# Row maxima of attention: in the turn of their projections, turned by a DMA transpose instead of identity products

**Trace summary.** The page is one execution under the profiler, slowest core; times in us unless marked ns, Lnnn a source line. Parts: engine busy times, 40 slices in busy tenths (PEclk is TensorE's granted clock), DMA queues, the critical chain, the costliest instruction groups (busy, mean ns, idle before and its releaser), DMA issues. The chain is left out here.

```text
span 987.0 us, 33603 instructions
## 1 busy us (share of the span) xinstructions
PE 869.8 (88%) x12904; PEld 610.0 (62%) x12904; DVE 783.7 (79%) x2498; ACT 673.9 (68%) x1183; POOL 745.9 (76%) x685
## 2 busy tenths in 40 slices
PE   5789999999998879899987998999999976998894
PEld 3456676676676656666654666767767654665663
DVE  6899898888889867776655889988888886965563
ACT  6688888879877736555555877787877763555552
POOL 6789999999988836666544999878888873666662
PEclk9999999999999979999998999999999997999997
DMA  5212232232142211122111021211222222121222
GB/s 155 69 32 66 35 77 67 35 72 40 34 108 46 29 40 44 54 44 87 39 28 54 13 35 35 34 35 34 35 46 34 46 34 51 42 44 44 86 64 83
DMA packets 88703, 50.57 MB, mean 51 GB/s; under 512 B 72162, under 2 KB 78050, under 8 KB 88548
## 3 DMA queue, kind: packets, MB, share of 16 engines
q1 hardware_dynamic: 81312, 35.29, 16.5%
q0 software_dynamic: 5888, 12.07, 4.7%
q10 hardware_dynamic: 1348, 1.05, 0.3%
HBM read 22.44 MB, written 9.18 MB: 32 GB/s over the span
## 5 line engine op out<-in xcount | busy, mean ns | idle before, releaser
L818 POOL TENSOR_TENSOR arena<-arena 128x1024 f16<-128x1024 f32 x190 | 351.1, 1848 | 64.4 <-ACT arena L1014 53.7
L1339 DVE CUSTOM_DVE_ANT_0 arena<-ps,mask_qk 128x512 bf16<-128x512 f32 (+3 forms) x512 | 224.8, 486 | 43.7 <-PE ps L1885 43.1
L1006 ACT ACTIVATE arena<-ps,lift 128x1024 f32<-128x1024 f32 (+1 forms) x192 | 186.7, 973 | 68.6 <-PE ps L1931 63.7
L1921 PE MATMUL ps<-arena 64*128 64x512 f16 (+3 forms) x1536 | 148.6, 299 | 14.6 <-ACT arena L1006 11.7
L869 POOL DMA_INDIRECT arena<-x_rows,arena x92 | 93.0, 1011 | 83.9 <-PE ps L2127 34.9
L1954 PE MATMUL ps<-arena 128*128 128x65 f16 x1280 | 130.8, 195 | 9.5 <-DVE XTl L1220 4.0
L1954 PEld LDWEIGHTS ps<-arena 128*128 128x128 f16 x1280 | 116.6, 97 | 21.9 <-DVE XTl L1220 4.5
L1955 PE MATMUL ps<-arena 128*128 128x64 f16 x1280 | 130.0, 193 | 0.0
L1956 PE MATMUL ps<-arena 128*128 128x65 f16 x1280 | 129.6, 193 | 0.0
L877 POOL DMA_INDIRECT y_rows<-arena x92 | 91.3, 992 | 49.6 <-ACT arena L1169 27.1
L1955 PEld LDWEIGHTS ps<-arena 128*128 128x128 f16 x1280 | 117.7, 99 | 0.3 <-issue 0.3
(11 more groups left out here) (286 smaller groups left out, 2698.8 us busy)
## 6 DMA issues: line engine op xcount, KB each, us to landing
stage<-in_L_ffn_W SPq DMA_DIRECT2D x4, 1024.0 KB, 5.8
arena<-y_rows SPq DMA_DIRECT2D x14, 256.0 KB, 3.4
x_rows<-XN SPq DMA_DIRECT2D x8, 256.0 KB, 2.5
arena<-x_rows,arena POOLq DMA_INDIRECT x92
y_rows<-arena POOLq DMA_INDIRECT x92
stage<-in_L_attn_Wkv SPq DMA_DIRECT2D x2, 512.0 KB, 6.4
T<-arena SPq DMA_TRANSPOSE x64
X<-in_L_attn_tokens SPq DMA_DIRECT2D x3, 256.0 KB, 5.2
```

Of the source, the lines that this page charges most:

```text
L818: g.tensor_tensor(PL[:, b, :, cols], P32[:, :, cols], PH[:, b, :, cols], ALU.subtract).then_inc(s_pl, 1)
L1006: a_.activation(P32[:, :, UNIT_AT[u]:UNIT_AT[u] + UNIT_W[u]], ps[:, 4:6, 0:UNIT_W[u]], ACT.Exp, bias=lift[:]).then_inc(s_ex_p, 1)
L1339: v_.tensor_tensor_reduce(masked[:, x, 0:w], ps[:, 2 + x, at:at + w], mask_qk[:, CH - w:CH], 1.0, NEG, ALU.add, ALU.max, accum_out=MX[:, i ...
L1921: mm(ps[:, 4 + x, at:at + w], keys, queries, start=(n_ == 0 and part == 0), stop=False)
```

**Starting point.**

| what | value |
|---|---|
| time, median of 3 runs (lowest to highest) | 987.08 us (986.99 to 987.52) |
| the profiled execution: its own time, its span | 988.81 us, 987.0 us |
| TensorE (PE) busy | 869.8 us, 88% of the span |
| VectorE (DVE) busy | 783.7 us, 79% |
| GpSimd (POOL) busy | 745.9 us, 76% |
| ScalarE (ACT) busy | 673.9 us, 68% |
| TensorE's mean granted clock | 0.977 of full speed |

**Computes.**

```python
q, k, v = (reshape(q) * scale, reshape(k), reshape(v))
sim = jnp.einsum('bhid,bhjd->bhij', q, k)
causal = jnp.triu(jnp.ones((n, n), dtype=bool), k=1)
sim = jnp.where(causal, mask_value, sim)
sim = sim - jax.lax.stop_gradient(jnp.max(sim, axis=-1, keepdims=True))
attn = jax.nn.softmax(sim, axis=-1)
out = jnp.einsum('bhij,bhjd->bhid', attn, v)
```

```python
x = x + 0.5 * _L0_ffn_ref(_layernorm(x, axis=-1), ...)
x = x + _L0_attn_ref(_layernorm(x, axis=-1), ...)
x = x + 0.5 * _L0_ffn_ref(_layernorm(x, axis=-1), ...)
x = x + 0.5 * _L1_ffn_ref(_layernorm(x, axis=-1), ...)
x = x + _L1_attn_ref(_layernorm(x, axis=-1), ...)
x = x + 0.5 * _L1_ffn_ref(_layernorm(x, axis=-1), ...)
```

**Modification.** The maxima of an item are taken in the turn in which it is projected, one turn earlier (`LAGS`). The calls move within the turn on TensorE and VectorE: each third of the maxima now stands after a part of the scores or behind the outputs. VectorE's reduction writes its unused full result over the products in PSUM instead of to a tile in SBUF. The maxima lie in two buffers (`MX`), and the SP queue issues a DMA transpose from `MX` to `NM` in place of the four products and ScalarE's copy; the sign moves into `sel` and `tri`. The projections of the second layer's first item stay within the expert stage, and its maxima stand alone between that stage and the layer.

```diff
@@ -180,13 +180,12 @@
         NM = carve([2, CH], F16)
-        MX = carve([TPB, 2, DH], F16)
+        MX = carve([2, TPB, 2, DH], F16)
         O32 = carve([TPB, 2, DH], F32)
...
         osc = carve([2, 2, TPB], F32)
-        masked = carve([2, CH], BF16)
         MX_DONE = (0, 2, 6, 8)
@@ -502,7 +501,7 @@
-        LAGS = (0, 1, 2, 3, 4, 5)
+        LAGS = (0, 0, 2, 3, 4, 5)
         TURNS = ITEMS + LAGS[-1]
@@ -614,6 +613,18 @@
                 def body(t):
+                    if 1 <= t <= ITEMS:
+                        m = t - 1
+                        j = base + m
+                        sp.wait_ge(s_mx_red, 8 * (j + 1))
+                        if j == 0:
+                            sp.wait_ge(s_mx_set, 3)
+                        else:
+                            sp.wait_ge(s_nm_in, 16 * j)
+                        if m >= 2:
+                            sp.wait_ge(s_st_ps, 3 * (j - 2) + 3)
+                        sp.dma_start_transpose(NM[:, m & 1].rearrange("p (i q) -> p i q", i=TPB),
+                                               MX[:, m & 1].rearrange("p i x d -> p (i x d)")).then_inc(s_nm_in, 16)
                     o = items(t)[4]
@@ -732,17 +743,17 @@
                 step(g.memset(sel[:], 0.0))
-                step(g.memset(sel[0:1], 1.0))
-                step(g.memset(sel[DH:DH + 1], 1.0))
-                g.memset(lift[:], EXP_LIFT)
+                step(g.memset(sel[0:1], -1.0))
+                step(g.memset(sel[DH:DH + 1], -1.0))
                 step(g.memset(mask_qk[:], 0.0))
...
                                      compare_op=ALU.is_ge, fill=NEG, base=0, channel_multiplier=1))
+                g.memset(lift[:], EXP_LIFT).then_inc(s_mask_set, 1)
...
-                g.memset(tri[:], BIG)
-                step(g.memset(tri_2, BIG))
+                g.memset(tri[:], -BIG)
+                step(g.memset(tri_2, -BIG))
                 for j, c in enumerate(TRI_AT):
@@ -750,18 +761,18 @@
                 step(g.tensor_copy(tri[DH:P], tri_2[DH:P]))
-                step(g.memset(tri[0:1], 1.0))
-                g.memset(tri[DH:DH + 1], 1.0).then_inc(s_tri_set, 1)
+                step(g.memset(tri[0:1], -1.0))
+                g.memset(tri[DH:DH + 1], -1.0).then_inc(s_tri_set, 1)
                 pool.wait_ge(s_tri_set, 1)
...
-                rows = MX[:, :, :, 1:DH - 1]
+                rows = MX.rearrange("p b i x d -> p (b i) x d")[:, :, :, 1:DH - 1]
                 pool.wait_ge(s_att_set, 1)
...
                         pool.wait_ge(s_mx_set, n_)
-                    g.affine_select(out=rows, in_=rows, pattern=[[0, TPB], [0, 2], [1, DH - 2]],
+                    g.affine_select(out=rows, in_=rows, pattern=[[0, 2 * TPB], [0, 2], [1, DH - 2]],
                                     compare_op=ALU.not_equal, fill=BIG, base=c, channel_multiplier=-1
@@ -1047,13 +1058,6 @@
-                    def minus_max():
-                        j = base + m
-                        act.wait_ge(s_nm_ps, j + 1)
-                        if m >= 2:
-                            act.wait_ge(s_st_ps, 3 * (j - 2) + 3)
-                        a_.activation(NM[:, m & 1], ps[:, 2, :], ACT.Copy, scale=-1.0).then_inc(s_nm_sb, 1)
-
                     kind, n, c = fill(a, t)[:3]
@@ -1083,8 +1087,6 @@
                         p_high_last(2)
-                    if m is not None:
-                        minus_max()
                     if t - 1 in STATS[a]:
@@ -1316,7 +1318,7 @@
-            def attention(a, turns=range(TURNS)):
+            def attention(a, turns=range(TURNS), projections_too=True, maxima_too=True):
                 base = a * ITEMS
@@ -1327,18 +1329,16 @@
                         dve.wait_ge(s_mx_ps, 3 * j + u + 1)
-                        if u == 0 and m >= 1:
-                            dve.wait_ge(s_nm_ps, j)
-                        n_ = 8 * j + MX_DONE[u]
+                        if j == 0 and u == 0:
+                            dve.wait_ge(s_mask_set, 1)
+                        if u == 0 and j >= 2:
+                            dve.wait_ge(s_nm_in, 16 * (j - 1))
                         for i, at in MAX_UNITS[u]:
...
                             for x in range(2):
-                                n_ += 1
-                                if n_ >= 3:
-                                    dve.wait_ge(s_mx_red, n_ - 2)
-                                v_.tensor_tensor_reduce(masked[:, x, 0:w], ps[:, 2 + x, at:at + w],
+                                v_.tensor_tensor_reduce(ps[:, 2 + x, at:at + w], ps[:, 2 + x, at:at + w],
                                                         mask_qk[:, CH - w:CH], 1.0, NEG, ALU.add, ALU.max,
-                                                        accum_out=MX[:, i, x, 0:1]).then_inc(s_mx_red, 1)
+                                                        accum_out=MX[:, m & 1, i, x, 0:1]).then_inc(s_mx_red, 1)
@@ -1406,13 +1406,11 @@
                     kind, n, c = fill(a, t)[:3]
-                    if m is not None:
-                        maxima(0)
-                    if p is not None:
+                    if p is not None and projections_too:
                         q_low()
                         k_low()
-                    if m is not None:
-                        maxima(1)
+                    if m is not None and maxima_too:
+                        maxima(0)
                     if t == ITEMS + 3:
@@ -1424,8 +1422,8 @@
                         ranks_half(a, 0)
-                    if m is not None:
-                        maxima(2)
+                    if m is not None and maxima_too:
+                        maxima(1)
                     if kind == "turn":
@@ -1453,6 +1451,8 @@
                         places_half(a, 0, 1)
+                    if m is not None and maxima_too:
+                        maxima(2)
                     if a == 0 and t == 0:
@@ -1665,7 +1665,7 @@
                     if t == 44:
-                        attention(1, range(1))
+                        attention(1, range(1), maxima_too=False)
                 else:
@@ -1703,6 +1703,7 @@
             moe(0)
+            attention(1, range(1), projections_too=False)
             attention(1, range(1, TURNS - 1))
@@ -1875,9 +1876,7 @@
                             pe.wait_ge(s_k_hi, j + 1)
-                            if m >= 1:
-                                pe.wait_ge(s_nm_sb, j)
-                        else:
+                        if j or u:
                             pe.wait_ge(s_mx_red, 8 * j + MX_DONE[u])
@@ -1887,20 +1886,10 @@
-                    def max_rows():
-
-                        pe.wait_ge(s_mx_red, 8 * (base + m) + 8)
-                        if m == 0:
-                            pe.wait_ge(s_mx_set, 3)
-                        for i in range(TPB):
-                            ins_ = mm(ps[:, 2, i * P:(i + 1) * P], MX[:, i].rearrange("p x d -> p (x d)"), identh[:],
-                                      start=True, stop=True)
-                        ins_.then_inc(s_nm_ps, 1)
-
                     def scores(u):
...
                         if u == 0:
-                            pe.wait_ge(s_nm_sb, j + 1)
+                            pe.wait_ge(s_nm_in, 16 * (j + 1))
                             if a == 1 and s == 0:
@@ -1973,30 +1962,27 @@
                         scores(0)
-                    if m is not None:
-                        maxima(0)
-                    if p is not None:
+                    if p is not None and projections_too:
                         project_q()
...
                         scores(1)
-                    if m is not None:
-                        maxima(1)
+                    if m is not None and maxima_too:
+                        maxima(0)
                     if z is not None:
                         project_out()
-                    if p is not None:
+                    if p is not None and projections_too:
                         project_v()
...
                         scores(2)
-                    if m is not None:
-                        maxima(2)
+                    if m is not None and maxima_too:
+                        maxima(1)
                     if v is not None:
                         outputs(0)
-                    if m is not None:
-                        max_rows()
-                    if v is not None:
                         outputs(1)
+                    if m is not None and maxima_too:
+                        maxima(2)
                     if t == ITEMS:
```

More of the change, by code:

```diff
@@ L325, in macaron_block @@
         s_mx_set = sem("mx_set")
+        s_mask_set = sem("mask_set")
         s_mx_ps = sem("mx_ps")
         s_mx_red = sem("mx_red")
-        s_nm_ps = sem("nm_ps")
-        s_nm_sb = sem("nm_sb")
+        s_nm_in = sem("nm_in")
         s_st_ps = sem("st_ps")
```

**Effect.** The edit cost 3.1% of the run time.

The changed kernel takes 1018.15 us (median of 8 runs, 1015.8 to 1022.13) against 987.65 us (8 runs): a ratio of 1.0311, 95% interval 1.0288 to 1.0334. It is 30 us slower, where 12 us faster was forecast.

The account below looks back on a forecast made before the run. TensorE was taken to bound the second layer's turns, with GpSimd as full in the first. Savings of 11, 4 and 4 us less 4 us added gave 15 us, shaded to 12: 975 us, in 958 to 993.

Parts of the forecast that it names:

- 0.35 us saved in every turn of the second layer: Second attention layer: removing four products saves 0.25 us of TensorE stream and 0.1 us of wait per turn, 11 us over 32.
- 4 us saved in the first layer: First attention layer: GpSimd's unchanged work allows about a third of the second layer's saving, 4 us.
- 4 us more saved in first and last turns: Layers' first and last turns: waits before the removed products beyond those already counted, of 27.3 us in all, save 4 us.
- 4 us for the maxima that run alone before the second layer: Between first expert stage and second attention layer: the first item's maxima run alone, adding about 4 us.
- The transpose stays off the path: Transpose replacing the four products: it has about a turn to land, so its latency should add nothing.
- ScalarE's copy counts nothing: ScalarE's negating copy, which waited 47.7 us for the products, leaves an engine with slack, so its removal saves nothing.
- The other side: VectorE may idle while ScalarE begins the query's high part; 64 turns 0.2 us longer give 1000 us; slower overall: 0.23.

**Why the prediction was wrong.**

A time 12 us shorter was forecast and one 30 us longer was measured. The prediction counted one saving, 0.35 us for the removed products and the wait ahead of them, in every turn, and it put at nothing what the new order of calls would make TensorE wait for in turns that have work of other blocks fitted in. That is the step that failed, and the main cause of the 30 us is there: the order of VectorE's list in these turns. VectorE must read a PSUM bank before TensorE's second output product may write it. The change put four reductions ahead of that reading in place of two shorter ones, and their products come, as those of the two did, only after the third part of the scores. Over the whole trace TensorE's waits ahead of the product with the values grew from 9.5 to 45.8 us, and all its waits from 103.2 to 135.7. In a turn with hidden units TensorE then stood 1.28 us instead of 0.20, and the turn took 10.01 us instead of 9.22. With VectorE's short fitted-in work moved ahead of these reductions, and nothing else altered, the ratio to the kernel before fell from 1.031 to 1.014 (1.011 to 1.018): about 17 of the 30 us. TensorE's waits ahead of that product fell from 45.8 to 19.1 us. Its mean granted clock was 0.963, no higher than the changed kernel's 0.967, so the clock did not give this back. In the kernel before, with no part of the change, 0.68 us of other VectorE work put ahead of the same reading lengthened the same turns by 0.60 us and most quiet turns by nothing.

Point by point:

- **0.35 us saved in every turn of the second layer, 11 us in all, because TensorE bounds it.** The size was nearly right where nothing is fitted in: 7.91 us instead of 8.20. The step that failed is "every turn". Of the second layer's 29 turns behind the first two, 8 have fitted-in work and lost 8.7 us together; the other 21 gained 3.2, less than half of the 7.4 us that 0.35 us in each would give. A mean busy share of 98% said that TensorE had no room, and nothing on which wait would end last once the calls were reordered.
- **4 us saved in the first layer, where GpSimd is the limit.** Here 23 of the 29 turns have fitted-in work. They rose by 16.7 us, and GpSimd fell from 48.06 to 46.65 busy us of 50. A full engine limits what a change can gain; it is no floor under what a new wait can cost.
- **4 us more saved in first and last turns, where the identity products had waited.** Nothing was saved. The 27.3 us that were read as these waits hold 15.1 us of the products' weight loads; TensorE itself stood 12.2 us ahead of them, 3.5 us of it in the first two turns of both layers and 1.9 in the last. In the changed kernel the first layer's first two turns took 4.4 us more, which no term allowed for. In them there is little else to run, so taking an item's maxima in the turn of its projections leaves TensorE waiting for VectorE between their thirds (0.97, 1.75 and 1.74 us). This is read from the traces; no run took it away.
- **4 us for the maxima that run alone before the second layer.** Right in size: TensorE was held from 543.42 to 547.88 us, and the first turn there grew by 4.23 us; this is all of the 4.1 us by which the second layer's opening grew.
- **The transpose stays off the path, and ScalarE's copy counts nothing.** The first held: 2.3 us from issue to landing, and the trace shows nobody waiting for it. The second fits: ScalarE was busy 41.9 us less and the kernel was no faster for it; no run tested it alone.
- **The other side: VectorE idles until the query's high part is ready, and pays later.** The idling came. VectorE's wait before the query's low part, over the whole trace, was in the kernel before

```profile
L1346 DVE SCALAR_TENSOR_TENSOR arena<-ps,arena x64: 683/692/693, 37.4 to 789.0; 128x512 f16<-128x512 f32 x64
its engine sat idle before it (us, times) until:
  ACT arena L1027: 11.5, 16
```

  and in the changed kernel

```profile
L1346 DVE SCALAR_TENSOR_TENSOR arena<-ps,arena x64: 656/692/693, 37.8 to 817.9; 128x512 f16<-128x512 f32 x64
its engine sat idle before it (us, times) until:
  ACT arena L1038: 50.7, 45
```

  But quiet turns have that idle time too (0.58 us in turns of 7.91 us) and are faster than before. In turns with hidden units, moving the fitted-in work alone cut it from 1.05 to 0.19 us, so there it came largely of the longer turn. It was the place of the fitted-in work that made the turn pay.
- **Left out of the sum: reductions that write their unused result to PSUM.** They take 519 ns instead of 486, and the reads of their accumulators 144 ns instead of 85. Alone, in the kernel before, this cost 1.5% (1.0 to 2.0). Undone alone in the changed kernel it gave back 1.0 points of the 3.1, against 1.7 for the order; on one chip these two runs took 1011.8 and 1004.94 us. Undone together with the order it gave back no more than the order alone (1.0126 against 1.0143, with intervals that overlap). So the two prices do not add; that they lie on one chain is the likely reason and is argued, not shown. This term was missing in the prediction, and it is the second cause.

With both undone, 1.3% remains, and its cause stays open. The trace of that run puts 10.2 us into the opening turns of the two layers, about 3 us of which came with the moved work itself, and 1.8 us into all the others, where turns with fitted-in work are still 10.9 us longer and the rest 9.1 us shorter. That the opening turns are the rest is argued from these traces and not tested by a run.

TensorE's clock takes a part in the opening turns. After the lone maxima, with 3.35 us of waiting in 4.46 us, the granted clock of the next two windows was 0.58 and 0.56, near the lower of its two levels (1.2 of 2.4 GHz), and a projection of 0.38 us took 0.63. In the first layer's opening the clock fell twice in the changed kernel (0.54 and 0.61 from 42 to 46 us, 0.60 and 0.55 from 52 to 56) and stayed at 1.00 in the kernel before. The kernel before has one fall in the second layer's opening (0.50 from 530 to 535 us), the changed kernel a second one behind the next maxima (0.50 from 555 to 560 us). The Trainium skill, on the page "TensorE: Matmul & The Clock Gate", section "HAM oscillation — how this bites in real kernels", tells of a matmul kernel whose waits for data send the clock down again at every step of its loop. Here too the falls stand behind waits.

How much of the time is the clock's was not tested. One minus the mean granted clock, times the span, gives 22.7 us of lost full-speed clock in the kernel before (0.977), 33.4 in the changed one (0.967) and 44.2 with both causes undone (0.956). By this estimate up to 11 of the 30 us, and all of the 1.3% that remains, could be lost clock; as the falls shown stand behind waits, it may itself follow from the added waits. The lengthening of the turns with hidden units is not: in the stretch in which they were read the granted clock was 1.00 before and after.

**What to carry to other kernels.**

When calls of a software pipeline are reordered, write down for every engine what now stands ahead of each release of a shared buffer, and who waits for that release; do it for every kind of turn, also those with fitted-in work, since a price for one turn times the number of turns hides them. Moving work out of a full engine gains only as long as the wait that ends last stays where it was. Work that is short and frees a buffer belongs ahead of long work that frees none; but long or late work put there blocks in its turn: with gates and routing moved ahead of the reductions as well, the kernel took 1022.11 us, 2.7% more than the kernel before, and TensorE's waits ahead of the maxima's products grew from 18.9 to 45.1 us.

**What the runs showed of the hardware that was not expected.**

A VectorE reduction with an accumulator costs more when its unused full result goes to PSUM in float32 than to SBUF in bfloat16: 519 ns against 486 on the mean of four shapes, and 144 ns against 85 for the read of the accumulator, over 512 of each; VectorE's rows return to 485 and 85 ns when the result goes to SBUF again. Memory and type changed together here, so which of the two costs the time is not shown. The DMA transpose of 128x512 float16 values held the queue's row for 1.19 us and landed 2.3 us after its issue, at its longest 5.2 us, with no wait for it shown anywhere in the trace, although the main queue's packets rose from 81312 to 116128.
